# GpSimd waits for its last gather to land at one group in 16 of two passes

### Which function is being tuned?

```python
# relation layer 1 (layer 3 has a weight of its own for each relation)
t = jnp.einsum('nd,rdo->rno', h, weight)          # 8 x 3125 rows of 256
msg = t[etype, src]                               # one row for each edge
agg = jax.ops.segment_sum(msg, dst, num_segments=h.shape[0])
return jax.nn.relu(agg + bias)
...
x = _layernorm(x + _L1_gnn_ref(...), axis=-1)
x = _layernorm(x + _L2_gnn_ref(...), axis=-1)
x = _layernorm(x + _L3_gnn_ref(...), axis=-1)
```

### What was edited?

Before it starts the gathers of a group whose number in the pass leaves 11 when divided by 16, GpSimd also waits until all four gathers of the group before have landed. The slot `r` is then 3, and `landed[r - 1]` is that of the group before, in the same turn of the ring. The new wait stands in `aggregate`, and so in both relation passes.

```diff
+REST, REST_AT = 16, 11
...
             for i in range(0, loops):
                 for r in range(ring):
                     pool.wait_ge(staged, i * ring + (r + 1))
+                    if (i * ring + r) % REST == REST_AT:
+                        pool.wait_ge(landed[r - 1], i * (16 * GRP) + 16 * GRP)
                     for j in range(r * GRP, (r + 1) * GRP):
                         pool.indirect_dma_start(rows[:, j, 0:words], None, table, bass.IndirectOffsetOnAxis(
                             ap=ring_row[:, j:j + 1], axis=0)).then_inc(landed[r], 16)
```

### Where does the old version spend its time?

One profiled execution on the slowest core, in us unless ns is written; L12 is line 12 of the kernel. 1 busy time (PEld: TensorE's weight loads), 2 busy tenths in 40 slices (PEclk: granted clock), 3 DMA queues, 4 the chain that ended last, 5 costly groups with the idle time before them and its releaser, 6 DMA issues. The chain is left out here.

```text
span 8256.3 us, 59867 instructions
## 1 busy us (share of the span) xinstructions
PE 3926.9 (48%) x13692; PEld 2741.9 (33%) x13692; DVE 3776.6 (46%) x8052; ACT 1614.3 (20%) x6640; POOL 5559.1 (67%) x5869
## 2 busy tenths in 40 slices
PE   4003016656677777875655510000056664756654
PEld 2001014444455665444433310000034452434433
DVE  6002013333366666543222368888866665232323
ACT  0000001111100000120000054444445561100000
POOL 6777767777777777227777637777757770377775
PEclk8556556787699999986677655555579997876676
DMA  3002012222266666443333446666665553333334
GB/s 117 3 3 66 3 37 105 105 105 105 102 210 202 205 203 200 91 166 103 103 102 102 85 99 202 200 201 201 189 161 181 180 181 99 127 102 103 103 101 92
DMA packets 422800, 1041.23 MB, mean 126 GB/s; under 512 B 160796, under 2 KB 185664, under 8 KB 415810
## 3 DMA queue, kind: packets, MB, share of 16 engines
q0 software_dynamic: 227264, 560.82, 24.3%
q1 hardware_dynamic: 195202, 476.71, 18.0%
HBM read 719.15 MB, written 318.00 MB: 126 GB/s over the span
## 5 line engine op out<-in xcount | busy, mean ns | idle before, releaser
L880 POOL DMA_INDIRECT rel_rows<-relation_rows,rel_ring_row x1664 | 1632.4, 981 | 1056.4 <-ACT rel_ring_end L865 555.8
L892 PE MATMUL rel_sums<-rel_rows,rel_hot 128*128 128x256 f32 x3328 | 1287.9, 554 | 897.7 <-DMA rel_rows<-relation_rows,rel_ring_row 897.7
L892 PEld LDWEIGHTS rel_sums<-rel_rows,rel_hot 128*128 128x128 f32 x3328 | 875.5, 276 | 1310.7 <-DMA rel_rows<-relation_rows,rel_ring_row 1147.3
L1884 POOL DMA_INDIRECT nmax_rows<-messages,nmax_ring_row x832 | 869.4, 1045 | 397.7 <-issue 252.3
L709 POOL DMA_INDIRECT rows_by_src<-spread_rows,spread_ring_place x832 | 809.5, 973 | 289.5 <-issue 253.2
L781 POOL DMA_INDIRECT both_rows<-batch_normed,both_ring_row x832 | 830.8, 999 | 253.9 <-issue 241.7
L916 DVE TENSOR_TENSOR g_acc<-rel_sums,g_acc 128x256 f32 x832 | 353.1, 424 | 1417.9 <-PE rel_sums L892 1357.2
L578 POOL DMA_INDIRECT records_by_dst<-sort_ring_rec,sort_ring_place x784 | 782.1, 998 | 248.6 <-issue 236.9
L688 PE MATMUL spread_p_r<-g_big,spread_hot_t 128*128 x1664 | 609.5, 530 | 369.3 <-ACT spread_hot_t L632 369.3
L2039 POOL TENSOR_SCALAR att_hot<-g_iota,g_rec 128x128 f32<-128x128 f32 x832 | 553.1, 681 | 281.6 <-PE att_sums L2084 232.7
L2084 PE MATMUL att_sums<-att_weighted,att_hot 128*128 128x260 f32 x1664 | 472.5, 433 | 241.1 <-ACT att_weighted L2055 139.6
(11 more groups left out here) (428 smaller groups left out, 5785.1 us busy)
## 6 DMA issues: line engine op xcount, KB each, us to landing
kept_rows<-nmax_rows SPq DMA_DIRECT2D x208, 528.0 KB
att_rows<-kept_rows SPq DMA_DIRECT2D x208, 528.0 KB
both_out_rows<-rows_by_src SPq DMA_DIRECT2D x208, 520.0 KB
rel_rows<-relation_rows,rel_ring_row POOLq DMA_INDIRECT x1664, 2.8
att_local_row<-local_of_edge SPq DMA_DIRECT2D x52, 512.0 KB, 4.8
relation_rows<-mix_table SPq DMA_DIRECT2D x25, 1024.0 KB
relation_rows<-rel_table SPq DMA_DIRECT2D x25, 1024.0 KB
rows_by_src<-spread_rows,spread_ring_place POOLq DMA_INDIRECT x832, 2.4
```

The lines of the kernel that those rows point to most:

```text
L880: pool.indirect_dma_start(rows[:, j, 0:words], None, table, bass.IndirectOffsetOnAxis(ap=ring_row[:, j:j + 1], axis=0)).then_inc(landed[r] ...
L892: last = nc.tensor.matmul(sums[:, 2 * r + q // 2, 0:width], hot[:, j, :], rows[:, j, :], start=q % 2 == 0, stop=q % 2 == 1)
L1884: pool.indirect_dma_start(rows[:, j, :], None, msg_dram.ap(), bass.IndirectOffsetOnAxis(ap=ring_row[:, j:j + 1], axis=0)).then_inc(landed[ ...
```

### What were the times without the change?

| | |
|---|---|
| time, median of 3 runs | 8255.97 us (8251.95 to 8264.15) |
| the profiled execution: its own time, its span | 8258.07 us, 8256.3 us |
| granted TensorE clock, mean | 0.717 |
| GpSimd busy | 5559.1 us (67%) |
| TensorE matmul busy | 3926.9 us (48%) |
| VectorE busy | 3776.6 us (46%) |
| ScalarE busy | 1614.3 us (20%) |
| first relation pass, first to last gather | 3637.6 to 4704.8 us |
| second relation pass, last gather | 8200.9 us |

### What was predicted before the run?

GpSimd's gather issue was taken to bound both passes, with no slack. 26 waits x 1.8 us = 47 us, nothing removed, on 8256 us gave 8303 us; it predicted 8302 us, range 8286 to 8316.

### Faster or slower?

New time over old: 1.0069, so slower.

| | before | after |
|---|---|---|
| median of 8 runs each | 8254.88 us (8243.36 to 8264.62) | 8312.96 us (8303.21 to 8317.52) |
| ratio to before, 95% interval | | 1.0069 (1.0058 to 1.0080) |
| profiled execution: its time, its span | 8258.07 us, 8256.3 us | 8316.19 us, 8314.4 us |
| granted TensorE clock, mean | 0.717 | 0.724 |

What follows compares the result with a forecast made beforehand.

Steps and rivals of the forecast that it cites:

- GpSimd's issue bounds the two passes: Both passes: GpSimd's gather issue, 1.28 us a gather and 5.1 us a group, sets the pace, with no slack.
- The number of waits, 26, and nothing hidden: Both passes: 13 groups a pass wait, 26 in all; TensorE has no backlog to fill the hole.
- The exposed landing, 2.8 us less 1.25 us: At each wait GpSimd stands until its last gather lands, 2.8 us after issue instead of 1.25 us, adding 1.55 us.
- The allowance for the restart and the issue gap, 0.2 to 0.3 us: At each wait, an estimated 0.2 to 0.3 us for waking and a possible issue gap, making 1.8 us.
- The last wait of each pass costs about the same 2 us: At each pass's end GpSimd stands longer, but transfers are the limit there and lose about the same 2 us.
- Nothing is removed: Whole kernel: the change takes no time away, so the 47 us of waits are added in full.
- The rival that the prediction named: Pauses drain a filling queue, returning all 52 us of longer gathers: 8251 us; chance of staying within 0.2% was 0.09.

### Why was the prediction right, and which term was too small?

The change makes GpSimd wait at 26 of 416 groups until its last gather has landed. The kernel became slower by 0.69%, 57 us. The main cause is that each wait exposes the landing of a gather on the engine that sets the pace: 3.56 us lay between two gathers where 1.25 us lay before. It was shown by moving only what the wait is for. With the waits aimed at transfers that had long landed, the loss was 0.02% (interval -0.07% to 0.11%); aimed at the gather before the last, it was 27 us; four times as many waits cost 216 us.

- **GpSimd's issue bounds the two passes: right.** The prediction read this from TensorE waiting for a DMA at all 416 groups while GpSimd stood for its indices only 2.4 us within the first pass. The 26 gaps add 63.6 us to GpSimd's idle time within the passes; less the 5.6 us by which its gathers got shorter that is 58.0 us, and the two passes grew by 57.9 us from first to last gather: nothing of it was hidden within them.
- **The number of waits, 26, and nothing hidden: right.** GpSimd's profile shows 25 gaps ended by its own gathers, 68.8 us; in the timeline there are 26, 71.4 us.
- **The exposed landing, 2.8 us less 1.25 us: right.** TensorE started 2.87 us after the last gather of such a group.
- **The allowance for the restart and the issue gap, 0.2 to 0.3 us: too small.** This is the term that was mis-sized. GpSimd started its next gather 0.69 us after TensorE had started on the same landing, both in the middle of the pass (3701.67 and 3702.36) and at its end (8236.64 and 8237.33). A gap behind such a wait is 2.55 us where the usual one is 0.30 us, so a wait in mid pass cost 2.25 us and not 1.8 us, which makes 26 x 0.45 = 12 us of the sum. A row of the kernel before could have warned: a gather started 0.30 us behind the one before even where nothing was waited for, and this gap may well come again behind a wait, which no run took apart.
- **The last wait of each pass costs about the same 2 us: right.** In the second pass GpSimd stood there 4.73 us, 4.4 us more than the usual gap, and 2.1 us came back, as the last matmuls stood 11.84 us behind the last gather and not 13.96 us. In the first pass it stood 4.1 us more than the usual gap, and 2.1 us came back as well (11.56 us for 13.67 us).
- **Nothing is removed: slightly wrong.** The gathers' busy time fell from 1632.4 to 1626.8 us, a fall by 5.6 us, where the kernels without such waits, with waits already met, and with waits for the last gather but one lie within 3.4 us (1632.4, 1630.9 and 1634.3 us). The rival that the prediction named, in which the pauses give all 52 us of the long gathers back, fell in size but not in kind: 5.6 us came back with 26 waits, 25.9 us with 104. At 0.2 to 0.25 us a wait against 2.25 us it didn't pay in either. Why some gathers take 1.3 us wasn't tried.

The corrected sum is 24 x 2.25 + 2.0 + 2.3 - 5.6 = 53 us, inside the interval of 48 to 66 us. It stays 4 us under the 57 us; stretches that the waits don't touch vary by as much, and the one before the first pass was 5.4 us longer in the profile after. The forecast of 47 us, 8302 us (its sum, counted from 8256 us, gives 8303 us), was low mainly by the restart, and its range of 8286 to 8316 us held the 8312.96 us, near its upper end.

That the gather's row says 0.95 us while the wait costs far more agrees with the Trainium skill, Perfetto Trace Analysis, section "DMA Instruction — SWDGE (GPSIMD)": the end that the profiler gives for such an instruction is when its descriptors are written, not when the data has moved. The traces agree: here the landing came 2.8 us after a start whose row lasts 0.95 us. The Trainium skill, DMA: Bandwidth & Descriptors, section "Anatomy of one DMA — SWDGE (gpsimd) path", gives a fit of 2.0 us plus bytes / 436e3; for 128 rows of 1,024 bytes that is an estimate of 2.3 us. This case's traces have 2.8 us, and by them the sum goes.

### What carries over to other kernels?

A wait of the issuing engine for its own last transfer costs the time from issue to landing, less the spacing at which it would have issued anyway, plus its restart, once for each wait; the busy time of the transfer's row says nothing of it. By an estimate from these numbers a wait is free once it is aimed at the third transfer from the last or earlier (3.56 us are less than three spacings of 1.25 us); measured were the last, the last but one, and the fifth from the last, which was free. Where transfers are already behind, part of what a wait exposes is waited for elsewhere anyway, so count what comes back at the end of the stretch: 2.1 of 4.4 us at the last wait here, and 8.7 of 10.2 us where, with four times as many waits, the last one stood only four gathers before the end.

### What did the runs show of the hardware that was not expected?

- Released by the same landing, GpSimd started its next gather 0.69 us after TensorE its matmul. Released by ScalarE at the start of the first pass (of the kernel before), it started 0.30 us after VectorE:

```profile
3637.27 4.35 DVE L901 TENSOR_TENSOR rel_hot<-g_iota,rel_ring_end 128x512 f32<-128x512 f32 x7 [5.55 <-ACT rel_ring_end L865]
...
3637.57 1.24 POOL L880 DMA_INDIRECT rel_rows<-relation_rows,rel_ring_row  x1 [248.12 <-ACT rel_ring_end L865]
```

  The remaining 0.39 us behind a landing wasn't taken apart.
- Some gathers take 1.3 us in place of 0.95 us, often 16 gathers after the last such one (43 of the 137 of the kernel before), 20.4 us apart. This is the kernel before, GpSimd's timeline with the short ones between left out:

```profile
3838.44 1.34 POOL L880 DMA_INDIRECT rel_rows<-relation_rows,rel_ring_row  x1 [0.30 <-issue]
...
3858.85 1.33 POOL L880 DMA_INDIRECT rel_rows<-relation_rows,rel_ring_row  x1 [0.30 <-issue]
...
3879.26 1.35 POOL L880 DMA_INDIRECT rel_rows<-relation_rows,rel_ring_row  x1 [0.30 <-issue]
```

  A full wait every 16 gathers halved their number (137 over 1.1 us to 65). At every 64th gather, a full wait left 120, a wait that was already met 133, and one that left a transfer under way 145. Behind a full wait they stay away for a while: of the 12 gathers that follow each of the 26 places, 25 were long in the kernel before, 23 with the wait already met, 9 with one transfer left under way and 4 in the kernel after. What makes them long wasn't tried.
- In the last 40 us of the second pass the transfers become slower, at gathers of the same size. Windows of the kernel before (us, PE, PEld, DVE, ACT, POOL busy, clock, DMA share, GB/s):

```profile
8140.00:8160.00 20.00, 12.25 (x32) 8.12 (x32) 6.16 (x12) 1.15 (x8) 15.28 (x16) 0.67 0.38 101
8160.00:8180.00 20.00, 10.79 (x27) 6.91 (x26) 5.47 (x11) 0.58 (x4) 15.12 (x17) 0.67 0.55 94
8180.00:8200.00 20.00, 11.34 (x24) 7.58 (x24) 2.54 (x6) 0.00 (x0) 15.12 (x17) 0.50 0.91 79
```

  GpSimd issues as fast as before (15.1 us busy of 20), yet the DMA engines are busy for 0.91 of the time in place of 0.38 and move 79 in place of 101 GB/s. The first pass ends in the same way (0.82 and 78 GB/s in its last full 20 us). That the last columns are padding, whose rows all have one address, may be the reason; it was argued from the layout only and not tried.
